# Inverse stage: the shifted upper sign rows of even chunks copied by VectorE, those of odd chunks moved by transfer

## The chip, the cores and the metric

The kernel runs on one core of a Trainium2 chip. The metric is the device time of one execution in microseconds. Before the change it is 2152.1 us, the median of three runs (2143.68 to 2156.0). TensorE is called PE, VectorE DVE, ScalarE ACT, GpSimd POOL and SyncE SP, as the profile calls them.

## The reference

Two layers on `x` of shape (16, 32, 256, 256) in float32, each a residual around a group norm:

```python
# --- layer 0 ---
x = x + _L0_conv_ref(_gn(x), L0_conv_weight, L0_conv_bias)
# --- layer 1 ---
x = x + _L1_conv_ref(_gn(x), L1_conv_weight, L1_conv_gamma, L1_conv_beta, L1_conv_running_mean, L1_conv_running_var)
```

Layer 0 is a spectral convolution: a 2D Hartley transform, 64 x 64 modes kept, channels mixed by a weight for each mode, the inverse transform, a bias. Layer 1 is a binary 3 x 3 convolution:

```python
xb = _binarize_act(x)          # the sign of the normed activation
wb = _binarize_weight(weight)  # the sign of the weight
out = lax.conv_general_dilated(xb, wb, window_strides=(1, 1), padding=((1, 1), (1, 1)), ...)
inv = gamma / jnp.sqrt(running_var + EPS)
out = out * inv[None, :, None, None] + (beta - running_mean * inv)[None, :, None, None]
return jax.nn.relu(out)
```

## The kernel before

Four stages run one after the other: weights are scaled and split in two halves of float16, a forward transform, the mixing of channels, and the inverse stage. The change is in the inverse stage alone (`inverse_stage`, from line 798). It makes the inverse transform, adds it to `x`, takes the sign against a cut for each channel, convolves, and stores.

The image rows lie on the 128 lanes as 4 rows (r = 0 to 3) x 32 channels: a block is four consecutive rows, an image has 64 blocks, and a chunk is `CB` = 8 blocks. So there are 8 chunks for each of the 16 images, 128 steps in all. The tile `y` holds a whole image in float32, one slot for each chunk. `whole` and `split` hold sign rows in bf16 with one column of border on either side, as rings of `RING` = 4 chunks. `whole` holds a chunk's rows as they are. In `split`, lanes 0 to 63 (rows 0 and 1 of a block) are at the block's own place, and lanes 64 to 127 (rows 2 and 3) one block further on, so that one matmul sees rows 2 and 3 of a block together with rows 0 and 1 of the next. The lower lanes are copied by DVE (`copy_rows`, L1047). The upper lanes are moved by a transfer from SBUF to SBUF that SP issues (`raise_rows`, L892, and L895 for the row that wraps round the ring, at chunks 3 and 7).

Each engine runs `step` for one chunk after the other, and a step works on several chunks: `at(n)` is the chunk n steps back. All order within an engine is as written:

- SP: `raise_rows` of the chunk one back, which waits for `signed`; at k = 1 the four `z_raw` loads (L885) for an image of the next pair; then the four loads of x for the slot three on (`load_x`, L901), which wait until the earlier image's store from that slot has landed.
- PE: `over_w` of this chunk, first half (inverse transform over columns, L1143); `conv` of the chunk three back, q = 0 (L1171); `over_w`, second half; `conv`, q = 1; `over_h` for a later chunk (L1129). `conv` with q = 0 waits for the raised rows and for the copied rows of its chunk.
- DVE: `add_x` twice (L1032), `finish` of the chunk four back (L1039), `z_low` (L979), `add_x` twice, `copy_rows` of the chunk one back (L1047), `finish` of the chunk three back.
- ACT: `sign` of the chunk one back (L1084), `relu` (L1090), `z_high` (L1076), the store of the chunk five back (L1096), `relu`.
- POOL: once for each image but the first, three operations that spread `z_raw` into `zin` (L941), when the transfer has landed. The first image's are made by DVE.

The steps of the first and the last pair of images are written out; those of the six pairs between lie in a hardware loop, 16 steps a turn. `conv_done`, `relu_done`, `o_done`, `y_done`, `signed`, `copied` and `raised` are counting semaphores.

Of the kernel before, what the change touches and what calls it, by code (L numbers as in the profile page):

```python
# [35 lines left out]
C, H, W, M = 32, 256, 256, 64  # L36
# [15 lines left out]
CB = 8  # L52
CHUNKS = NBLK // CB
RING = 4
# [743 lines left out]
def inverse_stage(nc, x, zfreq, out, w1, columns, consts, mean_x, out_scale):  # L798
# [4 lines left out]
    with ExitStack() as ctx:  # L803
        sb = lambda n, s, d=F32: ctx.enter_context(nc.sbuf_tensor(n, s, d))
        ps = lambda n, s: ctx.enter_context(nc.psum_tensor(n, s, F32))
        sem = lambda n: ctx.enter_context(nc.semaphore(n))
# [9 lines left out]
        whole = sb("whole", [128, RING * CB, W + 2], BF16)  # L816
        split = sb("split", [128, RING * CB, W + 2], BF16)
# [26 lines left out]
        x_in = [sem(f"xb_in{k}") for k in range(CHUNKS)]  # L844
        out_done = [sem(f"out_done{k}") for k in range(CHUNKS)]
        dft_h, z_hi, z_lo, z_spread = sem("inv_dft_h"), sem("zrow_hi"), sem("zrow_lo"), sem("z_spread")
        copied, raised = sem("copied"), [sem(f"raised{i}") for i in range(RING)]
        dft_w, y_done, signed = sem("inv_dft_w"), sem("y_done"), sem("signed")
        conv_done, relu_done, o_done = sem("conv_done"), sem("relu_done"), sem("o_done")
        PC = CB // 2  # L850
# [2 lines left out]
        def chunks_before(j, i, k):  # L853
            return (2 * j + i) * CHUNKS + k
# [17 lines left out]
        with nc.Block() as block:  # L872
            @block.sync
            def _(sp):
                sp.dma_start(ih[:, :, :].rearrange("p l h -> p (l h)"), consts["c_ih"]).then_inc(dft_consts_in, 16)

                def load_z(j, i, wait):
                    if wait and isinstance(j, int) and j == 1 and i == 0:
                        sp.wait_ge(z_first, 3)
                    elif wait:  # L880
                        sp.wait_ge(z_spread, 3 * (2 * j + i - 2))
                    for part, of in enumerate((slice(0, 64), slice(64, 128))):
                        for l in range(2):
                            at = 64 * ((part + l) % 2)
                            sp.dma_start(z_raw[at:at + 64, i, part, :, :].rearrange("p c m -> p (c m)"), zfreq[2 * j + i, of, l, :]).then_inc(z_in[i], 16)  # L885

                def raise_rows(j, i, k):

                    at = (k % RING) * CB
                    fit = CB - 1 if at + CB == RING * CB else CB  # L890
                    sp.wait_ge(signed, chunks_before(j, i, k) + 1)
                    sp.dma_start(split[64:128, at + 1:at + 1 + fit, :].rearrange("p n w -> p (n w)"),  # L892
                                 whole[64:128, at:at + fit, :].rearrange("p n w -> p (n w)")).then_inc(raised[k % RING], 16)
                    if fit < CB and k + 1 < CHUNKS:
                        sp.dma_start(split[64:128, 0, :], whole[64:128, at + fit, :]).then_inc(raised[k % RING], 16)  # L895

                def load_x(j, i, k, wait):
                    if wait:
                        sp.wait_ge(out_done[k], 64 * (2 * j + i))
                    for r in range(4):  # L900
                        sp.dma_start(y[32 * r:32 * r + 32, k, :, :], rows(x, 2 * j + i, r, k)).then_inc(x_in[k], 16)  # L901

                def step(at, there):

                    if there(1):
                        raise_rows(*at(1))
                    if there(0):
                        j, i, k = at(0)
                        first = not there(CHUNKS)
                        last = isinstance(j, int) and j == JOBS - 1 and i == 1  # L910
                        if k == 1 and not (isinstance(j, int) and j == JOBS - 1):
                            load_z(j + 1, i, wait=True)
                        if k + 3 < CHUNKS:
                            load_x(j, i, k + 3, wait=not first)
                        elif not last:
                            load_x(*((j, 1) if i == 0 else (j + 1, 0)), k + 3 - CHUNKS, wait=True)

                load_z(0, 0, False)
                sp.dma_start(of_group[:, :], consts["c_group"]).then_inc(consts_in, 16)
                sp.dma_start(pair[:, :], consts["c_pair"]).then_inc(consts_in, 16)  # L920
                sp.dma_start(conv_w[:, :, :].rearrange("p o y -> p (o y)"), w1).then_inc(consts_in, 16)
                sp.dma_start(cols[:, :], columns).then_inc(consts_in, 16)
                sp.dma_start(iw[:, :, :].rearrange("p l w -> p (l w)"), consts["c_iw"]).then_inc(dft_consts_in, 16)
                load_z(0, 1, False)
                for k in range(3):
                    load_x(0, 0, k, False)
                run(sp, step)
                for k in range(CHUNKS):
                    sp.wait_ge(out_done[k], 64 * NB)
# [30 lines left out]
            def _(dve):  # L960
# [81 lines left out]
                def copy_rows(j, i, k):  # L1042

                    n = chunks_before(j, i, k)
                    at = (k % RING) * CB
                    dve.wait_ge(signed, n + 1)
                    nc.vector.tensor_copy(split[0:64, at:at + CB, 1:1 + W], whole[0:64, at:at + CB, 1:1 + W]).then_inc(copied, 1)  # L1047

                def step(at, there):
                    if there(0):  # L1050
                        j, i, k = at(0)
                        if k == 0:
                            nc.vector.tensor_copy(cut_now[:, i:i + 1], cut[:, bass.ds(2 * j + i, 1)])
                    if there(0):
                        add_x(*at(0), (0, 1))
                    if there(4):
                        finish(*at(4), 1)
                    if there(1) and (m := z_with(*at(1))):
                        z_low(m, h_ps)
                    if there(0):  # L1060
                        add_x(*at(0), (2, 3))
                    if there(1):
                        copy_rows(*at(1))
                    if there(3):
                        finish(*at(3), 0)
# [51 lines left out]
            def _(pe):  # L1117
# [29 lines left out]
                def conv(j, i, k, q, first):  # L1147

                    if q == 0:
                        turns = 2 * (2 * j + i) + k // RING + 1  # L1150
                        pe.wait_ge(raised[k % RING], 16 * turns if k % RING < RING - 1 else 16 * turns + 16 * (2 * j + i + 1))
                        pe.wait_ge(copied, chunks_before(j, i, k) + 1)
                    elif k + 1 < CHUNKS:
                        pe.wait_ge(copied, chunks_before(j, i, k) + 2)
                    if not first:
                        pe.wait_ge(relu_done, QC * chunks_before(j, i, k) + q - 1)
                    every, upper, lower = slice(0, 128), slice(0, 64), slice(64, 128)
                    for two in range(2):
                        b0, of = (k % RING) * CB + 4 * q + 2 * two, 2 * two

                        parts = [[(of, 2, every, split, b0)], [(of, 2, every, whole, b0)], [(of, 2, every, whole, b0)], [(of, 2, every, split, b0 + 1)]]
                        if k == 0 and b0 == 0:
                            parts[0] = [(of, 1, upper, split, b0), (of + 1, 1, every, split, b0 + 1)]
                        if b0 + 2 == RING * CB:
                            parts[3] = [(of, 1, every, split, b0 + 1), (of + 1, 1, every, split, 0) if k + 1 < CHUNKS else (of + 1, 1, lower, whole, b0 + 1)]
                        for part in range(max(map(len, parts))):
                            for kx in range(3):
                                for r in (1, 2, 0, 3):
                                    if part < len(parts[r]):
                                        to, m, lanes, tile, b = parts[r][part]  # L1170
                                        ins = nc.tensor.matmul(c_ps[q][32 * r:32 * r + 32, to:to + m, :], taps[lanes, r, kx, :],  # L1171
                                                               tile[lanes, b:b + m, kx:kx + W], start=kx == 0, stop=kx == 2)
                    ins.then_inc(conv_done, 1)
# [79 lines left out]
```

## Time and profile before

| | |
|---|---|
| median of three runs | 2152.1 us |
| the profiled execution | 2149.74 us, span 2146.9 us |
| granted TensorE clock, mean | 0.846 of full speed |
| busy: PE, DVE, ACT, POOL | 69%, 80%, 60%, 35% of the span |
| instructions | 63345 |
| moved by the DMA engines | 552.99 MB, 258 GB/s on average |

All rows come from one profiled execution. The 40 slices of the page are some 53.7 us each; the inverse stage begins in slice 21 and fills the slices from 22 on. Busy shares are averages over stages with different limits, so the stage has to be read by itself.

### The profile page before, as it was taken

To read this page: it belongs to the slowest core of one execution; us is meant where nothing else is said; L and a number is where in the kernel's file an instruction comes from. 1 tells how busy PE (TensorE), PEld (TensorE's weight loads), DVE (VectorE), ACT (ScalarE), POOL (GpSimd) and SP (SyncE) were. 2 spreads that over 40 slices of the span, in tenths; PEclk is the share of its full clock that TensorE was granted. 3 is DMA by queue.
4 is the path that set the end of the run, shared out by engine and by line. 5 is a ranking of instruction groups with operands and counts; after the bars stand their busy time and mean duration, and the time that the engine had idled before them with its cause. 6 is when DMAs were issued, how large, how long until landed. Compare 5 with 4: busy or idle time off the path is not lost. (4 is left out here: it accounts for less than half of the span.)

```text
span 2146.9 us, 63345 instructions
## 1 busy us (share of the span) xinstructions
PE 1473.8 (69%) x25430; PEld 1064.2 (50%) x25430; DVE 1724.6 (80%) x2817; ACT 1298.7 (60%) x1187; POOL 743.5 (35%) x308
## 2 busy tenths in 40 slices
PE   0046766767657674444967888788888888888886
PEld 0046665666656664444964444444444444444443
DVE  7699988989889992211348999899898989989886
ACT  1577867878688882111225676566666656667665
POOL 0068877888778882000011110111210112121000
PEclk9987777777678877555888999899899999989998
DMA  7976656656565647777248999999999999999999
GB/s 314 354 253 207 219 189 208 201 190 216 196 209 190 221 161 245 240 258 240 83 144 186 312 311 322 302 310 317 295 330 291 320 306 303 320 293 325 311 324 290
DMA packets 193971, 552.99 MB, mean 258 GB/s; under 512 B 34720, under 2 KB 69664, under 8 KB 157856
## 3 DMA queue, kind: packets, MB, share of 16 engines
q1 hardware_dynamic: 164000, 405.61, 60.6%
q10 hardware_dynamic: 29696, 143.31, 19.3%
q8 instruction: 223, 3.65, 0.7%
q14 instruction: 52, 0.43, 0.1%
HBM read 346.56 MB, written 168.96 MB: 240 GB/s over the span
## 5 line engine op out<-in xcount | busy, mean ns | idle before, releaser
L430 POOL TENSOR_TENSOR g_lo<-x_or_w,g_hi 128x2048 f16<-128x2048 f32 x128 | 519.6, 4081 | 0.7 <-DVE g_hi L371 0.6
L1171 PE MATMUL c_ps<-whole,taps 128*32 128x512 bf16 x3120 | 418.2, 399 | 95.6 <-DMA split<-whole 86.5
L1171 PE MATMUL c_ps<-split,taps 128*32 128x512 bf16 (+2 forms) x3168 | 418.8, 392 | 0.0
L1032 DVE SCALAR_TENSOR_TENSOR y<-w_ps,out_scale,y 128x512 f32<-128x512 f32 x512 | 359.5, 739 | 66.2 <-PE w_ps L1143 60.6
L941 POOL TENSOR_TENSOR zin<-z_raw,nothing 128x1024 f16<-128x1024 f16 (+1 forms) x45 | 148.3, 3323 | 716.8 <-DMA z_raw<-zfreq 716.8
L1084 ACT ACTIVATE whole<-y,cut_now 128x2048 bf16<-128x2048 f32 x128 | 256.7, 2005 | 230.9 <-DVE y L1032 149.2
L1090 ACT ACTIVATE act_out<-c_ps,bn_shift,inv 128x1024 f32<-128x1024 f32 x256 | 305.8, 1196 | 102.0 <-PE c_ps L1171 71.8
L525 PE MATMUL y_ps<-bh,g_hi 128*128 128x68 f16 x4096 | 291.6, 222 | 94.7 <-POOL g_lo L430 62.9
L1039 DVE SCALAR_TENSOR_TENSOR y<-act_out,cols,y 128x1024 f32<-128x1024 f32 x256 | 338.4, 1323 | 20.7 <-ACT act_out L1090 12.7
L1143 PE MATMUL w_ps<-iw,zrow 128*128 128x256 f16 (+1 forms) x2048 | 299.5, 288 | 45.7 <-issue 31.3
L525 PEld LDWEIGHTS y_ps<-bh,g_hi 128*128 128x128 f16 x4096 | 274.4, 116 | 105.1 <-POOL g_lo L430 68.4
L341 DVE BATCH_NORM_STATS2 st<-x_or_w 128x6 f32<-128x512 f32 x512 | 309.2, 673 | 10.6 <-DMA x_or_w<-x 10.6
L450 ACT ACTIVATE x_or_w<-x_or_w,shift,rstd 128x1024 f32<-128x1024 f32 x256 | 297.0, 1239 | 21.4 <-POOL shift L421 21.4
L525 PE MATMUL y_ps<-bh,g_lo 128*128 128x68 f16 x2048 | 286.4, 222 | 0.0
L1171 PEld LDWEIGHTS c_ps<-whole,taps 128*32 128x32 bf16 x3120 | 141.1, 99 | 280.3 <-issue 149.1
L1143 PEld LDWEIGHTS w_ps<-iw,zrow 128*128 128x128 f16 (+1 forms) x2048 | 184.3, 102 | 176.3 <-issue 85.4
L525 PEld LDWEIGHTS y_ps<-bh,g_lo 128*128 128x128 f16 x2048 | 237.3, 118 | 0.0
L463 ACT CAST g_hi<-x_or_w 128x1024 f16<-128x1024 f32 (+1 forms) x128 | 181.6, 1469 | 0.0
L511 PE MATMUL st_ps<-mv,avg 128*128 128x4 f32 x128 | 29.4, 300 | 212.6 <-DVE mv L346 196.0
L1171 PEld LDWEIGHTS c_ps<-split,taps 128*32 128x32 bf16 (+1 forms) x3168 | 151.4, 99 | 18.8 <-issue 11.2
L1129 PE MATMUL h_ps<-ih,zin 128*64 128x256 f16 x1952 | 132.3, 279 | 36.4 <-DVE zrow L979 34.9
L659 PE MATMUL t_ps<-s,x_or_w 128*32 128x32 f16 (+1 forms) x4288 | 80.9, 248 | 109.9 <-issue 90.6
(79 smaller groups left out, 1913.2 us busy)
## 6 DMA issues: line engine op xcount, KB each, us to landing
x_or_w<-x SPq DMA_DIRECT2D x128, 1024.0 KB, 5.3
y<-x SPq DMA_DIRECT2D x512, 256.0 KB, 6.8
out<-y ACTq DMA_DIRECT2D x512, 256.0 KB, 6.6
x_or_w<-w_pairs SPq DMA_DIRECT2D x64, 512.0 KB, 7.2
split<-whole SPq DMA_DIRECT2D x96, 258.0 KB, 8.3
s<-spec SPq DMA_DIRECT2D x64, 260.0 KB, 4.7
wt<-w SPq DMA_DIRECT2D x8, 2048.0 KB, 22.8
w_pairs<-w_piece SPq DMA_DIRECT2D x16, 1024.0 KB, 4.1
```

What stands on the lines that cost most here:

```text
L341: ins = nc.vector.bn_stats(st[:, c, :], xin[:, k, c, :])
L430: nc.gpsimd.tensor_tensor(g_lo[:, k % 2, half_of(h), :], xin[:, k, half_of(h), :], g_hi[:, k % 2, half_of(h), :], ALU.subtract).then_inc(l ...
L450: ins = nc.scalar.activation(xin[:, k, c, :], xin[:, k, c, :], ACT.Identity, bias=shift[:, k, g:g + 1], scale=rstd[:, k, g:g + 1])
L463: nc.scalar.copy(g_hi[:, k % 2, c, :], xin[:, k, c, :]).then_inc(hi_act, 1)
L525: ins = nc.tensor.matmul(y_ps[half_unit][:, c, FN * h:FN * h + FN], g[:, k % 2, ch, w0:w0 + 128], bh[:, q, l, :], start=at == 0, stop=at = ...
L941: nc.gpsimd.tensor_tensor(zin[:, i, part, :, to:to + 32].rearrange("p s c m -> p (s c) m"), z_raw[:, i, part, :, of:of + 32].rearrange("p ...
L1032: nc.vector.scalar_tensor_tensor(out=s, in0=w_ps[q % 2][:, :, :], scalar=out_scale[:, :], in1=s, op0=ALU.mult, op1=ALU.add).then_inc(y_don ...
L1039: nc.vector.scalar_tensor_tensor(out=s, in0=act_out[:, q, :, :], scalar=cols[:, 0:1], in1=s, op0=ALU.add, op1=ALU.add).then_inc(o_done, 1)
L1084: nc.scalar.activation(whole[:, at:at + CB, 1:1 + W], y[:, k, :, :], ACT.Sign, bias=cut_now[:, i:i + 1]).then_inc(signed, 1)
L1090: nc.scalar.activation(act_out[:, q, :, :], c_ps[q][:, :, :], ACT.Relu, bias=shift[:, :], scale=inv[:, :]).then_inc(relu_done, 1)
L1143: ins = nc.tensor.matmul(w_ps[q % 2][:, c, :], zrow[0:rows_of[l], i, l, h0:h0 + 4, :].rearrange("v h c -> v (h c)"), iw[0:rows_of[l], l, : ...
L1171: ins = nc.tensor.matmul(c_ps[q][32 * r:32 * r + 32, to:to + m, :], taps[lanes, r, kx, :], tile[lanes, b:b + m, kx:kx + W], start=kx == 0, ...
```

## The change

At even chunks SP issues no raise any more. DVE copies the upper lanes as well, in a second copy that stands directly behind that of the lower lanes, and PE's `conv` waits for a new semaphore, `raised_dve`, at even chunks. Odd chunks, those with the row that wraps round the ring among them, are as before.

```diff
-        copied, raised = sem("copied"), [sem(f"raised{i}") for i in range(RING)]
+        copied, raised_dve, raised = sem("copied"), sem("raised_dve"), [sem(f"raised{i}") for i in range(RING)]
...
                 def step(at, there):
 
-                    if there(1):
+                    if there(1) and at(1)[2] % 2:
                         raise_rows(*at(1))
...
                     nc.vector.tensor_copy(split[0:64, at:at + CB, 1:1 + W], whole[0:64, at:at + CB, 1:1 + W]).then_inc(copied, 1)
+                    if k % 2 == 0:
+                        nc.vector.tensor_copy(split[64:128, at + 1:at + 1 + CB, 1:1 + W], whole[64:128, at:at + CB, 1:1 + W]).then_inc(raised_dve, 1)
...
                         turns = 2 * (2 * j + i) + k // RING + 1
-                        pe.wait_ge(raised[k % RING], 16 * turns if k % RING < RING - 1 else 16 * turns + 16 * (2 * j + i + 1))
+                        if k % 2 == 0:
+                            pe.wait_ge(raised_dve, CHUNKS // 2 * (2 * j + i) + k // 2 + 1)
+                        else:
+                            pe.wait_ge(raised[k % RING], 16 * turns if k % RING < RING - 1 else 16 * turns + 16 * (2 * j + i + 1))
                         pe.wait_ge(copied, chunks_before(j, i, k) + 1)
```

## Rows read from the trace of the kernel before

**Rows 1.** The page's 40 slices: busy tenths of DVE and of the DMA engines.

```profile
DVE  7699988989889992211348999899898989989886
...
DMA  7976656656565647777248999999999999999999
```

**Rows 2.** Groups by line and shape, from 870 us on: the row copy.

```profile
L1047 DVE COPY split<-whole 64x2048 bf16<-64x2048 bf16 x128 | 108.2, 845 | 0.0
```

**Rows 3.** Lines asked singly: duration ns min/median/max, first and last start.

```profile
L1084 ACT ACTIVATE whole<-y,cut_now x128: 1992/2006/2010, 1146.2 to 2123.5; 128x2048 bf16<-128x2048 f32 x128
...
L1047 DVE COPY split<-whole x128: 679/683/3407, 1151.7 to 2127.8; 64x2048 bf16<-64x2048 bf16 x128
```

**Rows 4.** Timeline of DVE over a step: start us, duration us.

```profile
1559.91 0.68 DVE L1047 COPY split<-whole 64x2048 bf16<-64x2048 bf16 x1
1560.52 1.27 DVE L1039 SCALAR_TENSOR_TENSOR y<-act_out,cols,y 128x1024 f32<-128x1024 f32 x1
...
1566.89 0.69 DVE L1047 COPY split<-whole 64x2048 bf16<-64x2048 bf16 x1
```

**Rows 5.** DVE's waits, 1146 to 2124 us: total us, times, longest.

```profile
DVE y L1032 <- PE w_ps L1143: 60.6, 44, 6.1
DVE y L1039 <- ACT act_out L1090: 7.9, 29, 1.2
DVE zrow L979 <- ACT zrow L1076: 3.9, 3, 2.1
DVE y L1032 <- DMA y<-x: 3.6, 7, 0.9
```

**Rows 6.** Timeline of DVE: first and last wait at the loop's turn, idle in brackets.

```profile
1382.75 1.60 DVE L1032 SCALAR_TENSOR_TENSOR y<-w_ps,out_scale,y 128x512 f32<-128x512 f32 x2 [4.76 <-PE w_ps L1143]
...
1888.38 1.60 DVE L1032 SCALAR_TENSOR_TENSOR y<-w_ps,out_scale,y 128x512 f32<-128x512 f32 x2 [5.56 <-PE w_ps L1143]
```

**Rows 7.** PE's waits, 1146 to 2124 us, the longest of them.

```profile
PE c_ps L1171 <- DMA split<-whole: 86.5, 58, 3.8
```

**Rows 8.** Timeline of PE: first and last conv that waited for a raise.

```profile
1207.47 0.39 PE L1171 MATMUL c_ps<-whole,taps 128*32 128x512 bf16 x2 [0.50 <-DMA split<-whole]
...
2119.47 0.39 PE L1171 MATMUL c_ps<-whole,taps 128*32 128x512 bf16 x2 [0.94 <-DMA split<-whole]
```

**Rows 9.** DMA issues: queue, count, KB each, median us from issue to landing.

```profile
y<-x SPq DMA_DIRECT2D x512, 256.0 KB, 6.8
...
split<-whole SPq DMA_DIRECT2D x96, 258.0 KB, 8.3
...
z_raw<-zfreq SPq DMA_DIRECT2D x64, 132.0 KB, 5.9
```

**Rows 10.** Windows: length, busy us of PE, PEld, DVE, ACT, POOL; PEclk, DMA share, GB/s.

```profile
1550.00:1600.00 50.00, 42.44 (x542) 23.93 (x539) 46.71 (x56) 34.28 (x27) 6.00 (x2) 0.97 1.02 335
...
1200.00:2100.00 900.00, 751.01 (x9285) 404.66 (x9284) 822.92 (x934) 594.44 (x458) 132.60 (x39) 0.93 1.00 311
```

**Rows 11.** The chain of waits, 1200 to 1232 us: start us, us, what.

```profile
1201.22 9.19 DMA out<-y
...
1212.26 13.03 DMA split<-whole
```

**Rows 12.** Timeline of SP's issues ahead of the raise at 1212.26.

```profile
1205.16 0.48 SPq L892 DMA_DIRECT2D split<-whole  x1
1205.68 3.15 SPq L885 DMA_DIRECT2D z_raw<-zfreq  x4
1210.43 1.78 SPq L901 DMA_DIRECT2D y<-x  x4
```

**Rows 13.** Timeline of DVE and POOL around a spread; last, a POOL operation undisturbed.

```profile
1219.89 2.56 DVE L1047 COPY split<-whole 64x2048 bf16<-64x2048 bf16 x1
1222.37 1.27 DVE L1039 SCALAR_TENSOR_TENSOR y<-act_out,cols,y 128x1024 f32<-128x1024 f32 x1
...
1221.85 3.62 POOL L941 TENSOR_TENSOR zin<-z_raw,nothing 128x1024 f16<-128x1024 f16 x1
...
1159.99 1.97 POOL L941 TENSOR_TENSOR zin<-z_raw,nothing 128x1024 f16<-128x1024 f16 x1
```

## Prediction: what the change does to the time

> **What bounds the kernel now.** I read the slices of the span first: the change touches only the inverse stage, the last 1000 us or so, and there VectorE (DVE) is at 8 to 9 tenths and the DMA engines are at 9 throughout [rows 1]. So there are two candidates for the bound, and the change moves work from one to the other.
>
> The group of row copies has 128 instructions, one for each of 16 images x 8 chunks [rows 2]. The timeline of one undisturbed step shows the work of DVE around them: from one copy (1559.91) to the next (1566.89) it is 6.98 us, with no idle time noted in between [rows 4]. The sign instructions give the pace over the stage: 128 of them, the first starting at 1146.2 and the last at 2123.5, so 977.3 / 127 = 7.70 us a step [rows 3]. An undisturbed step is DVE's own work; 0.7 us a step on average is disturbance.
>
> What DVE waited for in the stage sums to 60.6 + 7.9 + 3.9 + 3.6 = 76.0 us [rows 5]. Five waits of 4.4 to 6.1 us, 26.4 us together, lie where the hardware loop over image pairs turns back (the first and the last are shown) [rows 6]. The others come mostly from TensorE (PE), and PE itself waits 86.5 us in 58 places for the transfer `split<-whole` [rows 7], of which the change takes half away. Sorted by chunk, these are 26 waits and 26.9 us before convs of even chunks, and 32 waits and 59.5 us before odd ones; 13 of the odd ones, 32.5 us, are at chunk 1 of an image (the first of the 58 is at a chunk 7, the last at a chunk 4) [rows 8].
>
> Are the transfers a bound of their own? A step loads 4 x 256 KB of x and stores as much from the same tile, raises 258 KB, and has an eighth of 4 x 132 KB of `z_raw`: 2372 KB, 2.43 MB [rows 9]. At 6.98 us that asks for 348 GB/s. A stretch in which most steps run at DVE's pace delivers 335, the stage on average 311 [rows 10]. So at full pace the transfers fall slightly behind, and part of the 7.70 us is that debt being paid.
>
> **The change, part by part.**
>
> *Added on DVE:* 64 copies (16 images x 4 even chunks) of 64 lanes x 2048 bf16, the same form as the copy ahead of each. That copy's median is 683 ns [rows 3], but the next instruction starts 0.61 us after it [rows 4], which is its price on a full engine: 64 x 0.61 = 39.0 us. The new copies wait for nothing new, as `signed` has been waited for. Queued behind each is `finish` of the chunk three steps back, whose end lets PE's results be overwritten and a store go; it comes 0.6 us later. An even step becomes 7.59 us, an odd one stays at 6.98.
>
> *Hidden:* the copy of chunk 6 in the last step of a loop turn stands just ahead of DVE's 4.4 to 6.1 us wait [rows 6], and nothing that PE needs there depends on it: 5 x 0.61 = 3.0 us. Were that cover gone, they would be paid.
>
> *Removed from SyncE (SP):* 64 transfers of 258 KB, and their issues of 0.48 us each [rows 12]. What stands behind them on SP's queue, loads of x and z, moves up by that. PE's even waits (26.9 us) go altogether: the copy that replaces the transfer stands two steps ahead of the conv. PE gains no new wait but the one for that copy, in place of the one for the transfer.
>
> *Late next:* the odd chunks. The chain of waits through chunk 1 of an image reads: a store lands after 9.19 us, SP issues the x loads that waited for it, then the raise takes 13.03 us to land [rows 11]. The raise of chunk 0, four `z_raw` loads and the x loads were issued ahead of it [rows 12]. Two things ease it: 258 KB less ahead, at 311 GB/s 0.8 us, and DVE's own 0.6 us in the steps between the raise and its conv; 1.4 us together. The 13 waits at chunk 1, 2.5 us each, shrink to some 1.2 (16 us left); the 19 others, 27.0 us or 1.4 each, mostly vanish (I leave 6). So the odd 59.5 become 22, and of the 86.5 us three quarters go.
>
> *What DVE gets of that:* its waits that can follow from such a wait of PE are 60.6 - 26.4 + 7.9 = 42.1 us. I take two thirds rather than three quarters, as some have other causes: 28 us. The bounds are 0 and 42.1.
>
> *Sum:* 39.0 - 3.0 - 28 = +8.0 us, between -6.1 (all 42.1 back) and +36.0 (none). The profiled execution took 2149.7 us (span 2146.9), 2.4 under the median of the three runs, 2152.1. 2149.7 + 8.0 = 2157.7, so 2158.
>
> The demand of the transfers agrees with a large recovery: 2.43 - 0.13 = 2.30 MB in (7.59 + 6.98) / 2 = 7.28 us is 316 GB/s, below the 335 that a stretch delivered.
>
> *GpSimd's port.* DVE's copies are at times long: the mean is 845 against the median of 683 ns, 20.7 us over 128 [rows 2, 3]. The one at 1219.89 took 2.56 us beside a `zin` operation of GpSimd (POOL), and ended after POOL's second one is noted as begun [rows 13]; such a meeting comes about once per image. Would the new copy, right behind, be shut out by POOL's second operation? The rows say no: the `finish` that follows the copy took its usual 1.27 us, and it was POOL's operation that took 3.62 us, against the 1.97 of an undisturbed one [rows 13], a copy and most of a `finish` longer. DVE kept its place. I cost it at zero, with an upper bound of one undisturbed POOL operation at each of 15 spreads, 15 x 1.97 = 30 us, and none below zero, as nothing of POOL's is taken away.
> The Trainium skill (SBUF — State Buffer, "Who interferes with whom") states that a DVE copy in a two-port mode and a GpSimd instruction exclude each other for a whole instruction, and that issue order decides who blocks. By that rule POOL's waiting operation, issued before the second copy, could go first, which is rival 3; the rows above speak for DVE.
>
> **The rivals.**
>
> 1. *Slower: the odd raises stay late* (0.20). The place is SP's queue around chunk 1: the raise is late because x loads wait for stores to land and `z_raw` stands ahead, and the change touches neither. For it: 69% of PE's wait is at odd chunks. Against it: the even waits go anyway. Its price: DVE's idle time stays and the copy time is added, +36.0, 2186. It decides from the point where less than 22.8 of the 42.1 us come back; then the time is over 2152.1 + 10.8.
> The Trainium skill (SBUF — State Buffer, "A bandwidth-pool intuition that's wrong (but worth ruling out)") puts the usual end-to-end bottleneck at HBM rather than SBUF. A raise never leaves SBUF, so by that rule its removal brings the loads and stores little; no row here tells the two apart.
>
> 2. *Faster: the transfers were the true bound* (0.12). For it: DMA at 9 tenths in every slice of the stage, and 348 GB/s asked against 335 delivered. 64 x 258 KB is 16.9 MB, at 311 GB/s 54 us of transfer. Against it: undisturbed steps have no idle time on DVE, and its new 39.0 us can't be undercut. With all of the 76.0 us but the loop's 26.4 gone, 36.0 - 49.6 = -13.6, 2136.
>
> 3. *Slower: POOL gets between the two copies* (0.07). The z loads are issued in the step of chunk 1 and land some 13 us later, near the copies of chunk 2, an even one. +8.0 + 30 = +38, 2188.
>
> 4. *The copy isn't what it says* (0.03): reading lanes 64 to 127 and writing one row on, it could run at a lower rate than its neighbour. At twice the time, 39 us more: 2197. Against it: its form, type and columns are those of its neighbour.
>
> **How the numbers follow.** The forecast, DVE's copies mostly paid for by waits that vanish, has 0.58; its own range is 2147 to 2167. A difference of under 0.5% (10.8 us) can't be told from no change on this kernel. Of the 0.58, 0.45 lie within that and 0.13 above. Rival 2 gives 0.09 faster and 0.03 same; rivals 1, 3 and 4 give 0.30 slower. So faster 0.09, same 0.48, slower 0.43. The range reaches from 2142, halfway to rival 2, to 2187, over rival 1's time.
>
> **What would show it.** In the stage, DVE busy up by 64 x 0.68 = 44 us; the new copy at 0.68 us and the next instruction 0.6 us behind it; undisturbed steps alternating 7.59 and 6.98. PE's wait for `split<-whole` down from 86.5 to about 22 us, most of it at chunk 1. DVE's wait for PE down from 60.6 to about 35. The stage's rate slightly lower. Wrong if PE's wait at odd chunks stays near 59 us (rival 1), if a second copy takes 2 us and more beside `zin` (rival 3), if the median of the new copies is not 0.68 (rival 4), or if even steps come out near 6.98 us.

## The result, and the profile after

The changed kernel takes 2156.45 us (median of 15 runs, 2149.95 to 2161.45); the kernel before, run beside it, 2143.68 us (15 runs). The ratio is 1.0052, with a 95% interval of 1.0037 to 1.0068: 0.5% slower, some 11 us (the two medians are 12.8 us apart). The profiled execution has a span of 2158.6 us against 2146.9.

The page's slices of the kernel after, against [rows 1]:

```profile
DVE  7699988989889992111359999899998989989996
...
DMA  7976656656556656786257999999999999999998
```

They hardly tell the two kernels apart. The lines asked singly do (duration ns min/median/max, then first and last start), against [rows 3]:

```profile
L1086 ACT ACTIVATE whole<-y,cut_now x128: 2004/2006/2012, 1144.3 to 2134.7; 128x2048 bf16<-128x2048 f32 x128
...
L1047 DVE COPY split<-whole x128: 677/680/1946, 1149.7 to 2139.0; 64x2048 bf16<-64x2048 bf16 x128
...
L1049 DVE COPY split<-whole x64: 699/700/703, 1150.4 to 2135.3; 64x2048 bf16<-64x2048 bf16 x64
...
L1039 DVE SCALAR_TENSOR_TENSOR y<-act_out,cols,y x256: 1266/1283/4424, 1163.6 to 2149.6; 128x1024 f32<-128x1024 f32 x128
```

From the first sign to the last are 990.4 us, where it was 977.3: the 13.1 us lie in this stretch. The new copy (L1049) took 0.70 us each of the 64 times. What PE and DVE waited for in it, against [rows 5, 7]:

```profile
PE w_ps L1145 <- DVE y L1032: 90.0, 88, 2.4
PE h_ps L1131 <- DVE zrow L979: 48.9, 73, 2.9
PE w_ps L1145 <- issue: 31.0, 5, 6.3
PE c_ps L1176 <- DMA split<-whole: 6.0, 3, 3.4
```

```profile
DVE y L1032 <- PE w_ps L1145: 31.6, 19, 4.5
DVE y L1039 <- ACT act_out L1092: 2.2, 7, 0.8
DVE zrow L979 <- ACT zrow L1078: 1.1, 3, 0.8
```

PE's 86.5 us of waiting for raises are 6.0, in 3 places, and PE now waits for DVE. DVE's 76.0 us of waiting are 34.9, and 21.8 of those are the turns of the loop. The transfers carry less: against [rows 10],

```profile
1200.00:2100.00 900.00, 734.78 (x9177) 390.44 (x9169) 862.63 (x979) 582.95 (x453) 125.52 (x39) 0.95 0.98 290
```

290 GB/s instead of 311. The share of the stretch in which the transfers were busy hardly fell (0.98, where it was 1.00), though PE's waits for them are nearly gone: that share alone doesn't tell how near a bound they are.

An undisturbed stretch on DVE, against [rows 4]:

```profile
1238.09 0.68 DVE L1047 COPY split<-whole 64x2048 bf16<-64x2048 bf16 x1
1238.81 0.70 DVE L1049 COPY split<-whole 64x2048 bf16<-64x2048 bf16 x1
1239.54 1.28 DVE L1039 SCALAR_TENSOR_TENSOR y<-act_out,cols,y 128x1024 f32<-128x1024 f32 x1
...
1245.70 0.68 DVE L1047 COPY split<-whole 64x2048 bf16<-64x2048 bf16 x1
```

From row copy to row copy over an even chunk's copies are 7.61 us instead of 6.98. Between the signs, nearly every step is 6.98 or 7.6 us, but for the loop's turns and two steps in each image, of 8.9 us each. Those two are a new regularity. DVE and then POOL around one of them, against [rows 13]:

```profile
1216.63 3.33 DVE L1039 SCALAR_TENSOR_TENSOR y<-act_out,cols,y 128x1024 f32<-128x1024 f32 x1
...
1222.33 1.94 DVE L1047 COPY split<-whole 64x2048 bf16<-64x2048 bf16 x1
1224.30 0.70 DVE L1049 COPY split<-whole 64x2048 bf16<-64x2048 bf16 x1
...
1214.94 3.94 POOL L941 TENSOR_TENSOR zin<-z_raw,nothing 128x2048 f16<-128x2048 f16 x1 [65.99 <-DMA z_raw<-zfreq]
...
1218.83 2.96 POOL L941 TENSOR_TENSOR zin<-z_raw,nothing 128x1024 f16<-128x1024 f16 x1
...
1221.75 1.96 POOL L941 TENSOR_TENSOR zin<-z_raw,nothing 128x1024 f16<-128x1024 f16 x1
```

A `finish` takes 3.33 us and ends 1 us after POOL's first operation ended; a copy takes 1.94 and ends 0.6 us after the third. This meeting costs 2.05 + 1.26 = 3.3 us, and in 13 of the 15 spreads of this kernel the `finish` is met as here. Before, two instructions were met in most spreads as well, a copy and a later `finish`, but 8 of the 13 `finish` lost only 0.4 us, as this one behind the copy of [rows 13]:

```profile
1224.89 1.66 DVE L1039 SCALAR_TENSOR_TENSOR y<-act_out,cols,y 128x1024 f32<-128x1024 f32 x1
```

So a spread cost 2.3 us on average (32.5 us over the 14 that met something), and now costs 3.4 (44.0 over 13).

**The ledger.** All runs below are read in one way, from the first sign to the last: DVE's idle time by its waits, which are gaps of over 0.15 us; what it lost to *POOL's port*, that is by taking longer beside an operation of POOL, as the busy time of row copies and of `finish` over the count times what one takes undisturbed (0.683, for a second copy 0.700, for the two pieces of a copy in e4 0.698 and 0.219, and 1.276 us; for the kernel before 128 x (0.845 - 0.683) + 256 x (1.323 - 1.276) = 33 us); and the rest, which is work and the gaps under 0.15 us.

| kernel | first to last sign | DVE idle | lost to the port | rest | PE's wait for raises |
|---|---|---|---|---|---|
| before | 977.3 | 76.0 | 32.5 | 868.8 | 86.5 |
| after | 990.4 | 34.9 | 44.0 | 911.5 | 6.0 |
| difference | +13.1 | -41.1 | +11.5 | +42.7 | -80.5 |

The change pays 42.7 us for its copies (0.67 each), gets 41.1 back in idle time, and is slower by what the port took more. The experiments ask whether these three terms are what they seem.

### The profile page after: what moved, and what is told of

It is laid out like the page before. It is cut to its first block and busy times, and to the rows that moved or that the text cites. A ratio compares the mean times of both kernels' runs of the same rounds, so it can differ in the third digit from the quotient of the medians.

```text
span 2158.6 us, 63339 instructions
## 1 busy us (share of the span) xinstructions
PE 1463.6 (68%) x25430; PEld 1050.1 (49%) x25430; DVE 1777.7 (82%) x2881; ACT 1295.2 (60%) x1187; POOL 736.1 (34%) x308
## 5 line engine op out<-in xcount | busy, mean ns | idle before, releaser
L1086 ACT ACTIVATE whole<-y,cut_now 128x2048 bf16<-128x2048 f32 x128 | 256.8, 2006 | 311.3 <-DVE y L1032 260.2
L1176 PE MATMUL c_ps<-whole,taps 128*32 128x512 bf16 x3120 | 412.6, 395 | 10.1 <-DMA split<-whole 6.0
L1176 PE MATMUL c_ps<-split,taps 128*32 128x512 bf16 (+2 forms) x3168 | 412.5, 388 | 0.0
L941 POOL TENSOR_TENSOR zin<-z_raw,nothing 128x1024 f16<-128x1024 f16 (+1 forms) x45 | 140.8, 3155 | 736.7 <-DMA z_raw<-zfreq 571.1
L1032 DVE SCALAR_TENSOR_TENSOR y<-w_ps,out_scale,y 128x512 f32<-128x512 f32 x512 | 358.5, 738 | 32.4 <-PE w_ps L1145 31.6
L1039 DVE SCALAR_TENSOR_TENSOR y<-act_out,cols,y 128x1024 f32<-128x1024 f32 x256 | 354.6, 1386 | 15.0 <-ACT act_out L1092 6.5
L1092 ACT ACTIVATE act_out<-c_ps,bn_shift,inv 128x1024 f32<-128x1024 f32 x256 | 305.7, 1196 | 47.2 <-PE c_ps L1176 27.4
L1145 PEld LDWEIGHTS w_ps<-iw,zrow 128*128 128x128 f16 (+1 forms) x2048 | 177.6, 100 | 263.8 <-DVE y L1032 176.2
L1176 PEld LDWEIGHTS c_ps<-whole,taps 128*32 128x32 bf16 x3120 | 139.4, 98 | 188.7 <-issue 86.5
```

The source lines that it names most:

```text
L941: nc.gpsimd.tensor_tensor(zin[:, i, part, :, to:to + 32].rearrange("p s c m -> p (s c) m"), z_raw[:, i, part, :, of:of + 32].rearrange("p ...
L1032: nc.vector.scalar_tensor_tensor(out=s, in0=w_ps[q % 2][:, :, :], scalar=out_scale[:, :], in1=s, op0=ALU.mult, op1=ALU.add).then_inc(y_don ...
L1039: nc.vector.scalar_tensor_tensor(out=s, in0=act_out[:, q, :, :], scalar=cols[:, 0:1], in1=s, op0=ALU.add, op1=ALU.add).then_inc(o_done, 1)
L1086: nc.scalar.activation(whole[:, at:at + CB, 1:1 + W], y[:, k, :, :], ACT.Sign, bias=cut_now[:, i:i + 1]).then_inc(signed, 1)
L1092: nc.scalar.activation(act_out[:, q, :, :], c_ps[q][:, :, :], ACT.Relu, bias=shift[:, :], scale=inv[:, :]).then_inc(relu_done, 1)
L1145: ins = nc.tensor.matmul(w_ps[q % 2][:, c, :], zrow[0:rows_of[l], i, l, h0:h0 + 4, :].rearrange("v h c -> v (h c)"), iw[0:rows_of[l], l, : ...
```

## The experiments

Each ran beside the kernel before, 4 to 10 executions each; e1, e5 and e6 leave out a part of the computation, the others are whole. Medians in us, ratios with their 95% interval. Medians of the kernel before in the three groups of runs (e1 to e4, e5 to e8, e9 to e11) are 2144.5, 2141.8 and 2145.4.

| run | what it is | median | ratio | idle | port | rest | PE's wait for raises |
|---|---|---|---|---|---|---|---|
| e1 | transfers out, no copies | 2112.8 | 0.9844 (0.9816 to 0.9871) | 47.1 | 30.4 | 868.3 | 29.1 |
| e2 | change, bytes kept | 2178.8 | 1.0147 (1.0116 to 1.0179) | 46.3 | 54.6 | 905.6 | 29.1 |
| e3 | before, copies added | 2176.2 | 1.0147 (1.0122 to 1.0171) | 39.2 | 57.6 | 911.5 | 25.5 |
| e4 | all upper rows by DVE | 2202.9 | 1.0281 (1.0251 to 1.0311) | 16.2 | 61.2 | 955.6 | none |
| e5 | after, short spread | 2111.4 | 0.9840 (0.9788 to 0.9893) | 30.2 | 0.4 | 910.8 | 10.4 |
| e6 | before, short spread | 2137.3 | 0.9967 (0.9944 to 0.9990) | 100.3 | 0.2 | 870.6 | 99.6 |
| e7 | after, spread on ACT | 2111.4 | 0.9829 (0.9772 to 0.9885) | 32.5 | 0.6 | 911.4 | 9.9 |
| e8 | before, spread on ACT | 2140.0 | 0.9981 (0.9952 to 1.0011) | 93.8 | 0.1 | 870.8 | 83.8 |
| e9 | ACT, chunks 1 and 5 by DVE | 2123.6 | 0.9900 (0.9867 to 0.9933) | 61.4 | 0.3 | 892.2 | 70.1 |
| e10 | ACT, chunk 1 by DVE | 2128.0 | 0.9924 (0.9902 to 0.9947) | 76.0 | 0.3 | 881.3 | 80.3 |
| e11 | chunk 1 by DVE, else as before | 2142.0 | 0.9976 (0.9957 to 0.9996) | 54.0 | 29.0 | 880.2 | 66.0 |

### One half of the change at a time: e1 to e4

e1, against the changed kernel (the lanes of `split` are set to zero once, so that they can be read):

```diff
+                nc.vector.memset(split[64:128, :, :], 0.0)
                 in_turn(nc.vector.memset(half_r[:, :], -0.5))
...
-                    if k % 2 == 0:
-                        nc.vector.tensor_copy(split[64:128, at + 1:at + 1 + CB, 1:1 + W], whole[64:128, at:at + CB, 1:1 + W]).then_inc(raised_dve, 1)
...
-                        if k % 2 == 0:
-                            pe.wait_ge(raised_dve, CHUNKS // 2 * (2 * j + i) + k // 2 + 1)
-                        else:
+                        if k % 2:
```

> The changed kernel without its new copies: the even chunks' upper lanes are neither moved nor copied (that part of the computation is left out, odd chunks are whole), so this is the removal of 64 transfers alone. My theory (the waits for transfers go almost wholly, and what is left is VectorE's own work): the time is that of the changed kernel less 64 x 0.64 = 41 us, plus up to 15 us of waits that return because at 6.98 us a step 2.30 MB ask for 329 GB/s: 2115 to 2131, with PE's wait for raises under 30 us. Rival (the odd raises were what held it, the even ones only took their turn): PE's wait stays near 60 us and the time within 10 us of the kernel before, 2134 or more.

e2, against the changed kernel:

```diff
                     if there(1) and at(1)[2] % 2:
                         raise_rows(*at(1))
+                    elif there(1):
+                        spare_rows(*at(1))
...
+                def spare_rows(j, i, k):
+                    at = (k % RING) * CB
+                    sp.wait_ge(signed, chunks_before(j, i, k) + 1)
+                    if not (isinstance(j, int) and j == i == k == 0):
+                        sp.wait_ge(spared, 16 * (CHUNKS // 2 * (2 * j + i) + k // 2))
+                    sp.dma_start(spare[64:128, :, :].rearrange("p n w -> p (n w)"),
+                                 whole[64:128, at:at + CB, :].rearrange("p n w -> p (n w)")).then_inc(spared, 16)
```

ACT's `sign` also waits for the spare transfer that read its slot four chunks earlier.

> The changed kernel, but SyncE still moves the same 258 KB at each even chunk, into a spare tile that nobody reads; PE waits for VectorE's copy. It tells the load on the queues from the waiting. If the bytes and their turn in SyncE's queue made the odd raises late, PE's wait at odd chunks comes back, from 6 us towards 20 to 40, VectorE's idle time by as much, and the time is 5 to 20 us over the changed kernel (2161 to 2176). If only waiting for the even raises and VectorE's slower pace counted, it is as the changed kernel, within 4 us.

e3, against the kernel before:

```diff
+                    if k % 2 == 0:
+                        nc.vector.tensor_copy(spare[64:128, 1:1 + CB, 1:1 + W], whole[64:128, at:at + CB, 1:1 + W]).then_inc(spared, 1)
```

> The kernel before with all its transfers, and VectorE's 64 even copies added, into a spare tile that nobody reads: the cost of the copies alone. If copies cost their 0.64 us each whatever the rest does: +41 us, 2185. My theory: the slower pace gives the transfers time (2.43 MB in 7.28 us is 334 GB/s), so that VectorE's 76 us of idle time fall by 15 to 30 us and the kernel is +10 to +26, 2154 to 2170.

e4, against the changed kernel (and no `raise_rows` at all, PE waiting for `raised_dve` at every chunk):

```diff
-                    if k % 2 == 0:
+                    if k % RING < RING - 1:
                         nc.vector.tensor_copy(split[64:128, at + 1:at + 1 + CB, 1:1 + W], whole[64:128, at:at + CB, 1:1 + W]).then_inc(raised_dve, 1)
+                    else:
+                        nc.vector.tensor_copy(split[64:128, at + 1:at + CB, 1:1 + W], whole[64:128, at:at + CB - 1, 1:1 + W])
+                        nc.vector.tensor_copy(split[64:128, 0:1, 1:1 + W], whole[64:128, at + CB - 1:at + CB, 1:1 + W]).then_inc(raised_dve, 1)
```

> All upper rows copied by VectorE, no raise left: 64 more copies in the odd chunks, those of chunks 3 and 7 cut in two for the row that wraps round. My theory (VectorE's work is the only bound of the changed kernel): 64 x 0.61 + 32 x 0.15 = 44 us more than the changed kernel, less the 6 us of PE's waits, so 2193 to 2201. Rival (less transfer still helps): 2185 or less.

Measured: the transfers alone are worth 32 us (e1: 2112.8 against 2144.5), a little more than the 13 to 29 us that its expectation allowed. The copies alone cost 32 us (e3: 2176.2), more than the +10 to +26 expected: in the ledger 42.7 us of copies and 25.1 of port, less 36.8 of idle time, so it was the port that the expectation left out. e2 took 2178.8, where 2161 to 2176 was expected. PE's waits for raises in e1, e2 and e3 (one row of each kernel):

```profile
PE c_ps L1173 <- DMA split<-whole: 29.1, 16, 4.1
```

```profile
PE c_ps L1191 <- DMA split<-whole: 29.1, 14, 3.5
```

```profile
PE c_ps L1175 <- DMA split<-whole: 25.5, 15, 3.8
```

Read as a square: neither half 86.5 us, fewer bytes alone 29.1, the slower step alone 25.5, both 6.0. Part of that is by construction, as in e1, e2 and the changed kernel PE waits for no even raise. Before odd chunks alone the square is 59.5, 29.1, 20.0 and 6.0 (in e3 5.6 of the 25.5 are before even ones). So either half by itself takes away half to two thirds of the waits, and they don't add up. This fits a debt, a rate asked that is a little above the rate delivered, better than a place in a queue; e10 and e11 test it further.

e2 has both the copies and the bytes, and is as slow as e3. PE's waits are back at 29.1 us, all before odd chunks, but they cost little time. From the first to the last sign e2 takes 16.1 us more than the changed kernel (the medians, from two groups of runs, are 22 apart), and 10.6 of these are the port. The idle time is up by 11.4 and the rest down by 5.9, which is in good part one thing: short gaps ahead of `finish` that passed 0.15 us and so are counted as waits,

```profile
DVE y L1052 <- ACT act_out L1107: 12.5, 49, 1.2
```

where the changed kernel has 2.2 us in 7 such waits. With gaps of every length DVE stands still only some 5 us more.

The port is the surprise of this group. In e2 and e3 second copies are shut out, which never happens in the changed kernel. The timeline of DVE and then POOL in e2:

```profile
1284.46 1.80 DVE L1060 COPY split<-whole 64x2048 bf16<-64x2048 bf16 x1
1286.29 2.35 DVE L1062 COPY split<-whole 64x2048 bf16<-64x2048 bf16 x1
1288.67 2.87 DVE L1052 SCALAR_TENSOR_TENSOR y<-act_out,cols,y 128x1024 f32<-128x1024 f32 x1
...
1281.65 4.05 POOL L954 TENSOR_TENSOR zin<-z_raw,nothing 128x2048 f16<-128x2048 f16 x1 [55.48 <-DMA z_raw<-zfreq]
...
1285.66 2.42 POOL L954 TENSOR_TENSOR zin<-z_raw,nothing 128x1024 f16<-128x1024 f16 x1
1288.05 2.42 POOL L954 TENSOR_TENSOR zin<-z_raw,nothing 128x1024 f16<-128x1024 f16 x1
```

First copy, POOL's second operation, second copy (2.35 us, 1.65 too long), POOL's third, `finish` (2.87, 1.6 too long): they take turns. This is rival 3's mechanism: 8 of e2's 64 second copies took 2.35 us, 4 of e3's, and 11 of e4's 96. The Trainium skill's rule that issue order decides (SBUF — State Buffer, "Who interferes with whom") agrees with e2: the operation of POOL that stood waiting went ahead of the second copy. It doesn't agree with [rows 13], where POOL's second operation is noted as begun at 1221.85, `finish` at 1222.37, and `finish` took its usual 1.27 us all the same.

e4 has no raises left and costs 46 us more than the changed kernel (2193 to 2201 was expected as a time, 2202.9 measured), and in its ledger this is 44.1 us of copies, as expected, and 17.2 of port, less 18.7 of idle time. With DVE as the only bound, less transfer helps no more.

### The port: e5 to e8

e5 and e6, against the changed kernel and against the kernel before (one of 32 rows spread within the loop, the rest of the later images' `zin` left out):

```diff
                         m = part.stop - part.start
-                        nc.gpsimd.tensor_tensor(zin[:, i, part, :, to:to + 32].rearrange("p s c m -> p (s c) m"),
+                        n = 1 if wait else C
+                        nc.gpsimd.tensor_tensor(zin[:, i, part, 0:n, to:to + 32].rearrange("p s c m -> p (s c) m"),
```

> The changed kernel with GpSimd's spread cut to one of 32 rows in the loop (the later images' zin is mostly left out of the computation; VectorE's and PE's work is unchanged). It prices the port that GpSimd takes from VectorE. By VectorE's durations over their medians the changed kernel loses 45 us to it: 16 in row copies, 29 in finish. My theory: about that goes, the transfers being no bound at 7.28 us a step: 2108 to 2120. Rival (the long durations only take the place of other waits): idle time grows by what they lose, and the time stays over 2140.

> The kernel before with the same short spread. Its loss by durations is 33 us. If the transfers are a second bound there (348 GB/s asked for at 6.98 us a step), much of the 33 us comes back as waits for raises: 2120 to 2135. If not, 2111. Against the run with the short spread in the changed kernel this gives the change without the port: by the copies' 41 us and 41 us of idle time it should be within 0.5% either way, where with the port it is 0.5% slower.

e7 and e8, against the changed kernel and against the kernel before (POOL's loop spreads nothing any more):

```diff
+                def spread(j, i, n):
+                    if n == 0:
+                        act.wait_ge(z_in[i], 64 * (j + 1))
+                        act.wait_ge(dft_h, CHUNKS * (2 * j + i - 1))
+                    part, to, of = doubled[n]
+                    nc.scalar.mul(zin[:, i, part, :, to:to + 32].rearrange("p s c m -> p (s c) m"),
+                                  z_raw[:, i, part, :, of:of + 32].rearrange("p s c m -> p (s c) m"), 1.0).then_inc(z_spread, 1)
...
+                        if k in (3, 4, 5) and not (isinstance(j, int) and j == JOBS - 1):
+                            spread(j + 1, i, k - 3)
```

> The changed kernel with the whole spread done by ScalarE, one operation at the end of each of the steps k = 3, 4 and 5, where ScalarE has some 2 us of idle time before the next sign; nothing is left out. My theory: VectorE loses nothing to the port any more, and the time is that of the run with the short spread, plus up to 8 us where ScalarE's operation outlasts its idle time: 2110 to 2128. Rival (ScalarE's step gets too long and delays sign and relu): no gain, 2150 and more.

> The kernel before with the spread on ScalarE. My theory: as the short spread in the kernel before, 2115 to 2138, with PE's waits for raises higher than the 86.5 us of before, since steps without a blocked VectorE ask for transfers faster. Rival: the full 33 us are gained, 2111 or less.

In the changed kernel the short spread gains the whole of the port: 2111.4, some 45 us under it, where 44.0 was its entry in the ledger. In the kernel before it gains 4 us, 0.3% (2141.8 to 2137.3), although its entry was 32.5. Row copies and waits of e5:

```profile
L1048 DVE COPY split<-whole x128: 678/683/686, 1148.2 to 2088.4; 64x2048 bf16<-64x2048 bf16 x128
```

```profile
DVE y L1033 <- PE w_ps L1146: 26.7, 15, 5.2
DVE zrow L980 <- ACT zrow L1079: 2.0, 3, 1.1
DVE y L1040 <- ACT act_out L1093: 1.5, 5, 0.8
```

and the waits of DVE in e6:

```profile
DVE y L1033 <- PE w_ps L1144: 73.7, 50, 7.3
DVE y L1033 <- DMA y<-x: 11.4, 10, 2.2
DVE y L1040 <- ACT act_out L1091: 10.4, 38, 1.2
DVE zrow L980 <- ACT zrow L1077: 4.8, 5, 1.9
```

With the port's time gone, no copy is over 686 ns, and in e6 DVE's idle time rises from 76.0 to 100.3. It even begins to wait for the x loads themselves, 11.4 us. e6 and e8 came out 2 us over their expected ranges, and far over the 2111 of their rivals; e8's waits of PE, 83.8 us, are not over the 86.5 of before, as was expected, though its idle time rose as in e6. The kernel before has two bounds near each other: what DVE doesn't lose to the port, it loses to the transfers. They are not equal, as relief of the transfers alone gained 32 us (e1) and relief of DVE alone 4 (e6). In the changed kernel DVE is the one that counts.

So without the port the change is a gain: e5 against e6 is 2111.4 against 2137.3, 26 us, and e7 against e8 2111.4 against 2140.0, 29 us or 1.3%; the two ratios give 1.5%. e6's expectation had put the two within 0.5% of each other. The loss that was measured is this gain less the port, which the changed kernel pays in full (45 us) and the kernel before hardly at all (4 us).

e7 leaves nothing out and is the fastest complete version: 1.7% under the kernel before. ACT's new operations in it, from the groups by shape:

```profile
L1099 ACT ACTIVATE zin<-z_raw 128x1024 f16<-128x1024 f16 x28 | 29.5, 1054 | 0.0
L1099 ACT ACTIVATE zin<-z_raw 128x2048 f16<-128x2048 f16 x14 | 26.7, 1904 | 0.0
```

They take 56 us of ACT, of the 260.2 us that ACT waits for DVE before its signs in the changed kernel, and the time equals that of the short spread: ACT hides them wholly.

### How many chunks, and which: e9 to e11

e9 differs from e7 in the chunks that DVE copies (SP raises the others, and PE's waits follow):

```diff
-                    if k % 2 == 0:
+                    if k % 4 == 1:
```

> Spread on ScalarE, and only two chunks of an image (1 and 5) copied by VectorE, six raised by transfer; nothing is left out. Copies cost 32 x 0.64 = 20 us instead of 41; the transfers carry 32 x 258 KB more. From the two kernels with the spread on ScalarE (4 copies: 2111, 34 us idle; none: 2140, 100 us idle): if VectorE stays the bound, 2091; if half of the transfers' waits are back (33 us), 2124. I expect between, 2103 to 2120, so no more than a draw with four copies.

> Spread on ScalarE, only chunk 1 copied by VectorE, where PE waited longest in the kernel before (13 waits, 32.5 us of 86.5). Copies cost 16 x 0.64 = 10 us. If the lateness belongs to chunk 1's place in SyncE's queue, most of the transfers' waits go and the time is 2105 to 2120. If the load of the transfers is the cause, the wait moves on to the next chunk and the time is 2130 to 2145.

> The changed kernel with chunk 1 instead of the four even chunks copied by VectorE, the spread on GpSimd as it was; nothing is left out. By place in the queue: copies +10 us, idle time down by 20 to 30, the port unchanged: 2122 to 2135. By load: 2140 to 2155, the wait found at chunks 2 and 3.

e10 has `k == 1` there, and e11 is the same with the spread left on POOL. The largest sum among PE's waits for raises in e9:

```profile
PE c_ps L1187 <- DMA split<-whole: 70.1, 47, 3.5
```

The rest column is a straight line: 870.8, 881.3, 892.2 and 911.4 us for 0, 16, 32 and 64 copies, 0.63 to 0.67 us each. Idle time falls by less and less: 93.8, 76.0, 61.4, 32.5, or 1.1, 0.9 and 0.9 us a copy. Each further copy still gains more than it costs, up to four chunks of an image; e9 is slower than expected (2123.6, against 2103 to 2120), and four copies beat two by 12 us. From there on e4 shows the other side, where only 16 us of idle time are left.

Which chunk is taken matters less than how many. In e10 the wait of chunk 1 is gone, and of the 80.3 us 27.4 are at chunk 3, in 15 places; in e9 29.5 of 70.1, in 14. In the kernel before it was chunk 1 with 32.5. The wait moved on to the next crowded place, as the expectation by load has it. At 2128.0, though, e10's time lies between the two expectations (2105 to 2120, 2130 to 2145). e11 is mixed in the same way: its 2142.0 us lies in the range expected by load (2140 to 2155), while its idle time fell by 22.0 us, as expected by place. It is 0.24% faster than the kernel before, a seventh of e7's gain.

## Why the prediction was right, and where it was not

The time was forecast at 2158.0 and is 2156.45; as a difference, +8.0 us was forecast and some 11 to 13 came. That the two times lie 1.6 us apart is partly luck: the forecast set out from 2149.7 us, and the kernel before, run beside the changed one, took 2143.68. Its steps:

- *The bound.* Right that there are two and that work moves from one to the other. Left unsaid was how near they were to each other, so that time given back to DVE alone hardly shows (e6 and e8).
- *The copies:* 39.0 us forecast, 42.7 in the ledger. A copy was priced from a copy followed by a `finish`, at 0.61 us. The pair costs 0.72 and 0.73 us to the next start, and 0.2 of that comes back in a gap ahead of the next `finish` but one; 0.63 to 0.67 net. The term was small by a tenth.
- *The copy hidden at the loop's turn:* the five waits of 26.4 us are now 21.8, which fits 3 us hidden; no run isolates it.
- *PE's waits for raises:* mis-sized. I let 22 of the 86.5 us stand, and 6.0 were left. The step that failed is the reasoning from one raise: 0.8 us for the bytes ahead and 0.6 us for the pace, taken off each wait. The square of e1, e3 and the changed kernel fits a debt in rate better. My own sentence on the demand, 316 GB/s against 335, pointed to that, and I gave it no weight in the sum.
- *What DVE gets of that:* the size was right. The waits that the term names, 42.1 us before, are 31.6 - 21.8 + 2.2 = 12.0 now, so 30.1 came back where 28 was forecast. That two thirds of them came back although nearly all of PE's waits went is not what the term reasoned, so the size is partly luck. But DVE's idle time fell by 41.1 us in all, and the sum allowed for 3.0 + 28 = 31: the waits for `zrow` (2.8 us less) and for x loads (3.6 us, all gone) had no term, and the loop's turns gave 4.6 instead of 3.0.
- *GpSimd's port, costed at zero:* this step failed. It cost 11.5 us more. I asked only whether the *new* copy would be shut out. In the changed kernel it is not, in e2 it is, so the reading "DVE kept its place" was true of the rows shown and not in general. What I didn't ask is what a new rhythm of the steps does to the meetings of POOL and DVE: they now fall at the same place in almost every image and cost 3.4 us a spread, where they cost 2.3. That the rhythm is the reason is argued. The runs with POOL's full spread show that the entry goes with the number of second copies in an image: 30.4, 32.5 and 29.0 us with none or one (e1, before, e11), 44.0, 54.6 and 57.6 with four (after, e2, e3), 61.2 with eight (e4).
- *The rivals.* Rival 1, the odd raises staying late, is refuted: 6.0 us. Rival 2, the transfers as the true bound: its time of 2136 did not come, but of the 49.6 us of idle time that it saw gone 36.5 went, and removing 64 raises, which never leave SBUF, gained 32 us by itself (e1). Rival 3 didn't happen in the changed kernel; its mechanism did in e2, e3 and e4. Rival 4 is refuted: 0.70 us.

In the ledger the change is +13.1 us where the sum had +8.0: copies 3.7 more, port 11.5 more, idle time 10.1 less. The last two have opposite signs, and made the sum better than its terms. With the idle time sized right and the port at zero, the forecast would have been a gain of 2 us (39.0 - 41.1), and wrong in sign.

## What to carry to other kernels

When two resources are near level, price a change at both: time that one engine seems to lose may be free now, because the other would wait anyway, and becomes payable once the change lifts the other bound. Compare what a transfer queue is asked for in an undisturbed step with what it delivers, before reasoning about one late transfer. And when one engine becomes the bound, look at every other thing that takes time from it, here a spread on GpSimd that ScalarE could do for nothing; the change and that move together made the kernel 1.7% faster, where the change alone made it 0.5% slower and the move alone made no clear difference (0.2%, with an interval that takes in zero).

## What the runs showed of the hardware

The meetings of DVE and POOL were not expected in this form. A DVE copy of bf16 from SBUF to SBUF, and a DVE operation with two inputs in SBUF (`finish`), each wait for a POOL operation under way: 1.94 and 3.33 us instead of 0.68 and 1.28. The `add_x` and `z_low` rows, whose first input is in PSUM, stay at their durations in the same stretches (1.39 and 1.21 us). Who is next when both stand waiting depends on what follows: a `finish` right behind a copy went ahead of POOL [rows 13], a copy right behind a copy did not (e2). The second copy starts 0.03 us after the first has ended, a `finish` in its place 0.08 us before that end; that this gap lets POOL in is argued from the rows, and no run isolates it. Two copies in a row also cost 0.72 us to the next start, where a copy ahead of a `finish` costs 0.61.
